# A five-stage image tower: last stage put in another order, shared clearing of semaphores, other setup of both attentions

### What is the reference?

```python
h = tok_ref(x, learnable_weights)                     # 16 x 256 x 256: weighted sum of 3 channels
h = concatenate([cls_tok, h], axis=1)                 # 16 x 257 x 256
h = h + attention0(layernorm(h))                      # 16 heads, 4 key heads, rotary positions
h = h + experts(layernorm(h))                         # 4 experts, the best 2 for each row
h = h + attention1(layernorm(h))                      # 16 heads, causal, a slope for each head
h = h + bit_ffn(layernorm(h))

def bitlinear(x, w):                                  # in bit_ffn: gate, up (256 -> 1024), down (1024 -> 256)
    scale = 1 / clip(mean(abs(w)), 1e-5)
    wq = clip(round(w * scale), -1, 1) / scale
    s = 127 / clip(max(abs(x), axis=-1), 1e-5)
    xq = clip(round(x * s), -128, 127) / s
    return xq @ wq
# bit_ffn(x) = bitlinear(silu(bitlinear(x, wg)) * bitlinear(x, wu), wd)
```

### What was edited?

The CLS keys `KBA` are cleared by one transfer from a zeroed row instead of by memsets on VectorE and GpSimd. In the second attention the bias rows are made on VectorE ahead of the expert rows, on top of the constant key rows, and key stacks are then plain copies. Semaphores are cleared by five engines, a fifth each. In the last stage the normalised tiles come ahead of the weight sums; scales are taken for tiles 0 to 2, 3 to 17 and 18 to 32, and the third weight's levels follow the first product; each step turns the input of tile k + 1 directly after the gate and up products; the rounding of the input goes from ScalarE to GpSimd; the loops are unrolled; each tile is stored once it is added.

```diff
...
         with self.nc.Block() as block:
+            fifth = lambda i: self.sems[i::5]
+
             @block.sync
             def _(sp):
-                for sem in self.sems:
+                for sem in fifth(0):
                     sp.sem_clear(sem)
+
+            @block.gpsimd
...
         def _(sp):
+            sp.dma_start(ID[:], ident).then_inc(id_in, 16)
...
-                sp.wait_ge(k_zero, 1)
-                sp.wait_ge(bias_step, 6)
+                sp.wait_ge(bias_step, 8)
                 for par in range(2):
                     for row, part in enumerate((AH, AL)):
                         a = 64 * par + 48 + row
                         sp.dma_start(AUG[a:a + 1, :, :], part[:, par, :]).then_inc(aug_in, 16)
+            sp.wait_ge(zk, 1)
+            sp.dma_start(KBA[:].rearrange("p b q c -> p b (q c)"), ZK[:].rearrange("p (b c) -> p b c", b=1).broadcast_to([P, B, NPAIR * P])).then_inc(kba_zero, 16)
...
-                pool.memset(AUG[:], 0.0).then_inc(k_zero, 1)
...
             pool.memset(MP[:], 0.0).then_inc(mp0, 1)
-            pool.wait_ge(f_in, NFIRST)
+            pool.wait_ge(id_in, 16)
...
-                pool.memset(KBA[:, B // 2:], 0.0).then_inc(k_zero, 1)
...
+            def bias_rows():
+
+                steps = [0]
+
+                def link(ins):
+                    steps[0] += 1
+                    ins.then_inc(bias_step, 1)
+                    dve.wait_ge(bias_step, steps[0])
+                dve.wait_ge(f_in, NFIRST)
+                link(nc.vector.memset(AUG[:, :, KEY:KEY + 1], 0.0))
+                link(nc.vector.tensor_copy(AUG[:, :, 0:KEY], ROWK[:].rearrange("p (a t) -> p a t", a=1).broadcast_to([P, NPAIR, KEY])))
+                for par in range(2):
+                    link(nc.vector.tensor_scalar(AF[:, par], POS[0:NPAIR], SLC[:, par:par + 1], None, ALU.mult))
+                    link(nc.vector.tensor_copy(AH[:, par], AF[:, par]))
+                    link(nc.vector.tensor_tensor(AL[:, par], AF[:, par], AH[:, par], ALU.subtract))
+
             def key_rows(k):
-                rows = ROWK[:].rearrange("p (a t) -> p a t", a=1).broadcast_to([P, KP, KEY])
                 if causal:
                     dve.wait_ge(aug_in, 64)
-                    nc.vector.tensor_tensor(KS[:, k], AUG[:, :, 0:KEY], rows, ALU.add).then_inc(stacks, 1)
+                    nc.vector.tensor_copy(KS[:, k], AUG[:, :, 0:KEY]).then_inc(stacks, 1)
                 else:
-                    nc.vector.tensor_copy(KS[:, k], rows).then_inc(stacks, 1)
+                    nc.vector.tensor_copy(KS[:, k], ROWK[:].rearrange("p (a t) -> p a t", a=1).broadcast_to([P, KP, KEY])).then_inc(stacks, 1)
 
...
-                nc.vector.memset(KBA[:, 0:B // 2], 0.0).then_inc(setup, 1)
...
-                dve.wait_ge(k_zero, 2)
-                dve.wait_ge(setup, SETUP_C + (5 if causal else 6))
+                if not causal:
+                    dve.wait_ge(k_zero, 1)
+                dve.wait_ge(kba_zero, 16)
+                dve.wait_ge(setup, SETUP_C + (4 if causal else 5))
...
                 if n == -3:
+                    nc.vector.memset(ZK[:], 0.0).then_inc(zk, 1)
                     if causal:
...
+        XPARTS = [slice(0, 3), slice(3, 18), slice(18, NT)]
...
+            for k in range(NT + 3):
+                step(k)
...
+            for t in range(NT):
+                sp.wait_ge(yd, t + 1)
+                if t == CLS:
+                    sp.dma_start(out[:, 0, :], H[0:B, CLS, :]).then_inc(out_done, 16)
+                else:
+                    first = 1 + (t % 2) * P
+                    sp.dma_start(out[t // 2, first:first + P, :], H[:, t, :]).then_inc(out_done, 16)
+            sp.wait_ge(out_done, 16 * NT)
...
+            def x_integers(t):
+                par = t % 2
+                group = 0 if t < 3 else 1 if t < 18 else 2
+                pool.wait_ge(q1, 5 * group + 5)
+                after(pool, xi, t - 1)
+                pool.tensor_scalar(XR[:, par], XA[:, t], XS[:, t:t + 1], MAGIC, ALU.mult, ALU.add).then_inc(xr, 1)
...
+            def step(k):
+                if live(k + 2):
+                    x_integers(k + 2)
...
-            def x_round(t, par):
-                after(act, xi, t - 1)
-                nc.scalar.activation(XR[:, par], XA[:, t], ACT.Copy, scale=XS[:, bass.ds(t, 1)], bias=MAGIC).then_inc(xr, 1)
...
+            def step(k):
                 if live(k):
-                    act.wait_ge(gate, k + 1)
-                    after(act, u, k)
-                    nc.scalar.activation(SG[:], PG[:].rearrange("p a f -> p (a f)"), ACT.Silu, scale=XG[:, 0, bass.ds(k, 1)]).then_inc(sg, 1)
+                    silu(k)
+                if live(k + 1):
+                    turn_x(k + 1)
                 if live(k - 1):
-                    act.wait_ge(q2, 5 * (k - 1) + 4)
-                    after(act, ui, k - 2)
-                    nc.scalar.activation(UR[:, other], U[:, other], ACT.Copy, scale=Q2[:, other, 3:4], bias=MAGIC).then_inc(ur, 1)
+                    u_round(k - 1)
                 if live(k - 2):
-                    act.wait_ge(up_, k - 1)
-                    after(act, yf, k - 3)
-                    nc.scalar.activation(UT[:, par], PT[:], ACT.Copy).then_inc(ut, 1)
-                if live(k + 1):
-                    turn_x(k + 1, other)
-                if live(k + 2):
-                    x_round(k + 2, par)
-
-            act.wait_ge(q1, 5)
-            x_round(0, 0)
-            x_round(1, 1)
-            turn_x(0, 0)
-            slots(step)(act)
+                    turn_u(k - 2)
...
+                    if t == 0:
+                        pe.wait_ge(wq, 2 * m + 2)
...
+                if t == 0:
+                    pe.wait_ge(wq, 6)
...
+            def step(k):
                 if live(k):
-                    gate_up(k, par)
+                    gate_up(k)
+                if live(k + 1):
+                    turn_x(k + 1)
                 if live(k - 3):
-                    down(k - 3, other)
+                    down(k - 3)
                 if live(k - 2):
-                    turn_u(k - 2, par)
-                if live(k + 1):
-                    turn_x(k + 1, other)
-
-            turn_x(0, 0)
-            pe.wait_ge(wq, 3 + 3 * 2)
-            slots(step)(pe)
+                    turn_u(k - 2)
...
+            for i in range(NT):
+                ins = nc.vector.tensor_scalar(XA[:, i], H[:, i, :], st.MEAN[:, i:i + 1], st.RSTD[:, i:i + 1], ALU.subtract, ALU.mult)
+                if i == 2 or i == NT - 1:
+                    ins.then_inc(xa, 1)
+
+            def x_scales(g):
+
+                t = XPARTS[g]
+                dve.wait_ge(xa, 1 if g == 0 else 2)
+                nc.vector.tensor_reduce(XM[:, t], XA[:, t], AX.X, ALU.max, apply_absolute_value=True).then_inc(q1, 1)
+                dve.wait_ge(q1, 5 * g + 1)
+                nc.vector.tensor_scalar(XW[:, t], XM[:, t], 1e-5, 1.0 / 127.0, ALU.max, ALU.mult).then_inc(q1, 1)
+                dve.wait_ge(q1, 5 * g + 2)
+                nc.vector.reciprocal(XS[:, t], XW[:, t]).then_inc(q1, 1)
+                for m in range(2):
+                    nc.vector.tensor_scalar(XG[:, m, t], XW[:, t], WMEAN[:, m:m + 1], None, ALU.mult).then_inc(q1, 1)
+
+            def weight_levels(m):
+
+                dve.wait_ge(wr, m + 1)
+                nc.vector.tensor_scalar(RAW[:, m], RAW[:, m], MAGIC, 1.0, ALU.subtract, ALU.min).then_inc(wq, 1)
+                dve.wait_ge(wq, 2 * m + 1)
+                nc.vector.tensor_scalar(WQ[:, m], RAW[:, m], -1.0, None, ALU.max).then_inc(wq, 1)
 
             dve.wait_ge(wtot, 1)
-            link(nc.vector.tensor_scalar(WMEAN[:, 0:3], PM[:, 0:3], 1.0 / (D * F), 1e-5, ALU.mult, ALU.max))
-            link(nc.vector.reciprocal(WINV[:, 0:3], WMEAN[:, 0:3]))
-            link(nc.vector.tensor_scalar(WMEAN[:, 0:3], WMEAN[:, 0:3], 1.0 / 127.0, None, ALU.mult))
-            with dve.Fori(0, GRPS) as m:
-                for t in range(GT):
-                    i = m * GT + t
-                    ins = nc.vector.tensor_scalar(XA[:, i], H[:, i, :], st.MEAN[:, bass.ds(i, 1)], st.RSTD[:, bass.ds(i, 1)], ALU.subtract, ALU.mult)
-                ins.then_inc(xa, 1)
-            dve.wait_ge(xa, GRPS)
-            nc.vector.tensor_reduce(XM[:], XA[:], AX.X, ALU.max, apply_absolute_value=True).then_inc(q1, 1)
-
-            dve.wait_ge(q1, 1)
-            nc.vector.tensor_scalar(XM[:], XM[:], 1e-5, None, ALU.max).then_inc(q1, 1)
-            dve.wait_ge(q1, 2)
-            nc.vector.reciprocal(XS[:], XM[:]).then_inc(q1, 1)
-            for m in range(2):
-                ins = nc.vector.tensor_scalar(XG[:, m], XM[:], WMEAN[:, m:m + 1], None, ALU.mult)
-            ins.then_inc(q1, 1)
-            dve.wait_ge(q1, 4)
-            nc.vector.tensor_scalar(XS[:], XS[:], 127.0, None, ALU.mult).then_inc(q1, 1)
-            for m in range(3):
-                dve.wait_ge(wr, m + 1)
```

(171 more changed lines are left out.)

20 lines of the change are left out of this document (5 added, 15 removed).

### What did one profiled run look like?

One profiled execution on the slowest core, in us unless ns is written; L12 is line 12 of the kernel. 1 busy time (PEld: TensorE's weight loads), 2 busy tenths in 40 slices (PEclk: granted clock), 3 DMA queues, 4 the chain that ended last, 5 costly groups with the idle time before them and its releaser, 6 DMA issues. The chain is left out here.

```text
span 2177.0 us, 49014 instructions
## 1 busy us (share of the span) xinstructions
PE 1733.3 (80%) x17474; PEld 1300.3 (60%) x17475; DVE 1244.9 (57%) x2473; ACT 1036.5 (48%) x1558; POOL 531.5 (24%) x525
## 2 busy tenths in 40 slices
PE   8999927999997710599999999992499999943774
PEld 6888814566654610488888888882255666521442
DVE  5888856787874252133333333332867777528774
ACT  6776624666663122233333333331166666434774
POOL 3333332222220047200000000004534343102552
PEclk9999957999998555799999999996699999976998
DMA  8400020111110135110010010002122222110002
GB/s 283 149 2 2 2 70 25 33 30 33 29 34 4 44 130 183 54 40 29 29 39 29 29 39 29 29 30 75 45 74 64 74 61 66 37 60 0 1 0 77
DMA packets 109079, 112.25 MB, mean 52 GB/s; under 512 B 15472, under 2 KB 100992, under 8 KB 108672
## 3 DMA queue, kind: packets, MB, share of 16 engines
q1 hardware_dynamic: 102656, 93.32, 13.7%
q0 software_dynamic: 6272, 16.85, 2.5%
HBM read 56.03 MB, written 31.53 MB: 40 GB/s over the span
## 5 line engine op out<-in xcount | busy, mean ns | idle before, releaser
L1707 DVE TENSOR_REDUCE at_MX<-at_BANKS 128x4 f32<-128x1024 f32 (+1 forms) x224 | 267.6, 1219 | 103.2 <-PE at_BANKS L1301 103.2
L2282 DVE SCALAR_TENSOR_TENSOR moe_XN<-moe_P,moe_XN 128x512 f32<-128x512 f32 x144 | 99.6, 692 | 359.7 <-PE moe_P L2146 359.7
L1077 ACT ACTIVATE at_PT<-at_BANKS 128x1024 f32<-128x1024 f32 (+1 forms) x256 | 227.0, 916 | 161.6 <-PE at_BANKS L1334 159.0
L2062 ACT ACTIVATE moe_XN<-moe_P 128x512 f32<-128x512 f32 x144 | 85.9, 597 | 325.0 <-PE moe_P L2146 325.0
L2159 PE MATMUL moe_PY<-moe_W2H,moe_XN 128*128 x1152 | 200.2, 273 | 2.3 <-DVE moe_XN L2286 2.3
L2146 PE MATMUL moe_P<-moe_XN,moe_W1H 128*128 128x256 f16 x1152 | 197.7, 274 | 3.2 <-DVE moe_XN L2275 1.5
L2146 PE MATMUL moe_P<-moe_XN,moe_W3H 128*128 128x256 f16 x1152 | 196.8, 273 | 0.0
L2146 PE MATMUL moe_P<-moe_XN,moe_W1L 128*128 128x256 f16 x576 | 157.6, 274 | 0.0
L2146 PE MATMUL moe_P<-moe_XN,moe_W3L 128*128 128x256 f16 x576 | 157.1, 273 | 0.0
L2159 PE MATMUL moe_PY<-moe_W2L,moe_XN 128*128 x576 | 157.0, 273 | 0.0
L864 POOL DMA_INDIRECT at_YG<-moe_ys,SLOTI x2 | 1.7, 854 | 603.2 <-POOLq L66 602.9
(11 more groups left out here) (391 smaller groups left out, 4267.7 us busy)
## 6 DMA issues: line engine op xcount, KB each, us to landing
tok_X<-in_x SPq DMA_DIRECT2D x48, 256.0 KB, 3.7
moe_RAW<-in_w SPq DMA_DIRECT2D x12, 1024.0 KB, 6.3
moe_xs<-tok_ZERO SPq DMA_DIRECT2D x36, 256.0 KB, 2.6
moe_XG<-moe_xs SPq DMA_DIRECT2D x36, 256.0 KB, 2.8
moe_ys<-moe_YB SPq DMA_DIRECT2D x36, 256.0 KB, 2.2
at_QS<-at_RH SPq DMA_DIRECT2D x128, 32.0 KB
at_QS<-at_RH SPq DMA_DIRECT2D x64, 64.0 KB
at_KS<-at_RKH SPq DMA_DIRECT2D x64, 64.0 KB
```

Source lines behind the costliest of these rows:

```text
L1077: nc.scalar.activation(PT[:, p % 4, :, 0:w_], slots.at(f"T{p}")[:, :, 0:w_], ACT.Exp, scale=SCALE).then_inc(pt, 1)
L1707: nc.vector.tensor_reduce(out, src, AX.X, ALU.max).then_inc(mx, 1)
L2062: nc.scalar.activation(SG[:, fp % 2], P13[:, fp % 2], ACT.Silu, scale=1.0 / WS).then_inc(sg, 1)
L2282: nc.vector.scalar_tensor_tensor(out=GF[:, fp % 2], in0=P13[:, 2 + fp % 2], scalar=1.0 / WS, in1=SG[:, fp % 2], op0=ALU.mult, op1=ALU.mult ...
```

### How long did it take before?

| | before |
|---|---|
| median of 3 runs | 2173.76 us (2173.15 to 2177.06) |
| profiled execution | 2178.81 us, its span 2177.0 us |
| TensorE busy | 1733.3 us (80% of the span) |
| VectorE busy | 1244.9 us (57%) |
| ScalarE busy | 1036.5 us (48%) |
| GpSimd busy | 531.5 us (24%) |
| granted TensorE clock, mean over the span | 0.898 |
| last stage up to its first product on VectorE, 1946 to 1993 us | TensorE busy 4.29, VectorE 31.09, ScalarE 16.92 us of 47 |
| last stage, steady part, 1993 to 2157 us | TensorE busy 113.45, VectorE 118.41, ScalarE 123.02, GpSimd 80.77 us of 164 |
| store and last clearing, 2157 to 2177 us | VectorE busy 0.30 us of 20, DMA engines 64% busy |

### What was predicted before the run?

The last stage was taken to decide most, through VectorE's idle setup and TensorE's wait each tile. Savings of 57 there, 12 and 3 in the attentions and about 7 for clearing sum to 79 us: 2095 us, 8 in 10 between 2070 and 2122.

### Did it help?

| | before | after |
|---|---|---|
| median in the comparison (4 runs each) | 2175.41 us (2173.15 to 2179.23) | 2089.46 us (2086.45 to 2093.6) |
| profiled execution | 2178.81 us, span 2177.0 us | 2093.6 us, span 2091.7 us |
| granted TensorE clock, mean over the span | 0.898 | 0.908 |

The account below looks back on a forecast made before the run.

Parts of the forecast that it names:

- 57 in the last stage: Last stage: about 10 us net from its setup, about 33 from the steady loop, 14 from the stores at the end.
- Steady tile: Last stage's loop: without TensorE's 1.37 us wait for the turned tile, 3.8 us a tile instead of 4.84, saving about 33.
- Setup of the last stage: Ahead of the loop: first product near 1970 instead of 1992.60 us, some 13 us deferred into the loop, about 10 net.
- The end: Stores and clearing behind the last tile: of 14.37 us some 4 or 5 remain, 14 saved.
- Second attention: Its setup: bias rows prepared early and key clearing given to a transfer free about 12 us on VectorE.
- First attention: Its setup: rows prepared early and key clearing given to a transfer should free 3 us.
- the danger: Both attentions: the 4 MB of zeros hold up the stacks queued behind them, about 17 us each; slower had chance 0.03.
- Clearing: Between stages: semaphores cleared on five engines instead of one save about 7 us over the stages.
- The strongest way to a slower kernel: Zeros delay both attentions, unrolled streams starve TensorE, tile stays 4.84 us or more: about 2185 us; slower had chance 0.03.

### Why was the prediction right in its direction and its mechanism, and which terms were off?

The main cause: the kernel became faster by 87 us, 2175.41 to 2089.46 us, because the last stage lost its waits. With the last stage of the change alone, in the kernel before, the time fell to 2112.21 us, 69 of the 87 us. Within that stage the largest part, 31 us by the ratios, is the place of one operation. Turning the next input tile right behind the gate and up products, instead of at the end of the step, lets the gate product find its tile ready: with the turning alone put back at the end, the changed kernel took 2125.12 us, its tile 4.61 us instead of 3.58, and TensorE waited 1.28 us before every gate product again.

The prediction said 2095 us, from a sum of 79 us (57 in the last stage, 12 and 3 in the attentions, 7 for clearing). The median came out 6 us below that. Terms missed on both sides, so part of this closeness is luck:

- **Steady tile, 3.8 us expected, about 33 us over 33 tiles.** The mechanism was right, the size a little low. A tile, 4.78 us on average before, takes 3.59 us in the long run (96.9 us for the last 27 tiles). Over the 32 steps between first and last product that is 32 x (4.78 - 3.59) = 38 us. The prediction gave the pipeline 0.33 us of loss over the 3.47 us that the old tile keeps without its wait; it was 0.12.
- **Setup of the last stage, "nets about 10 us".** This term was mis-sized: the new order is worth 4 to 6 us. The new order makes the normalised tiles ahead of the weight sums and puts the third weight's levels and the scales of tiles 3 to 32 off into the loop. With the old order on VectorE put back alone, the changed kernel took 2096.91 us, 3 us more by the ratios, and its last stage 169.0 us, beside 163.3 to 165.0 us in three traces with the new order. The first product did come 21.9 us sooner after the stage's start, as forecast (25.18 against 47.04 us; the forecast was 22 to 23). But 3.9 of these needed no new order: with the old one put back it came 43.14 us after the start. TensorE's program, which the change also altered, starts the gate product there as soon as the first weight's levels are ready (1965.78 us), while VectorE ends the last ones at 1970.4 us. And the work put off cost 14.1 us between the first and the last product (126.56 against 112.46 us; forecast 13), nearly all of it in the first five tiles (29.65 against 16.14 us). So work put off on an engine that is nearly full in the loop (VectorE busy 87%) was paid for later, in full. An estimate from these rows: of the 18.0 us that the order brings ahead of the first product, the tiles put into the wait give about 10 (10.71 us of tiles, less 0.9 us by which the weight sums came later), the work put off about 8, and it costs 14 later. The gain would then be all from the waiting time that the tiles fill; the tiles moved and nothing deferred was not tried.
- **The end, 14 us saved.** It was 16.8: 2.9 us remain behind the last addition where 19.7 stood, not 4 or 5.
- **Second attention, about 12 us.** By the runs it was 8 to 10: with its old setup put back the kernel took 2099.73 us, 9.6 us more than with the first attention's put back. In the traces TensorE's first products with the CLS keys, behind all waits of the setup, come about 12 us sooner (58.9 to 60.9 us behind the first request for expert rows, against 71.4 to 72.0), so the forecast is not refuted. VectorE's wait of 9.53 us for the bias rows, the addition of 5.09 us and the operation stretched to 7.44 us are gone as forecast, but VectorE now waits 10.22 us for expert rows. That the 4 MB of zeros delay those rows is possible, but not tried.
- **First attention, 3 us.** The times can't tell this from nothing: with its old setup put back the kernel took 2090.09 us, 1 us more by the ratios, within the intervals. In the traces TensorE's first products with the CLS keys come 3 us sooner after the stage's start (37.3 to 38.3 us against 40.5 to 41.0), and the whole stage scatters by more than that. What the prediction named as the danger, zeros in front of other transfers, happened there in small. A 4 KB write behind the zeros landed after 11.0 us instead of 1.3, and the query stacks left 0.9 us sooner after the stage's start, though they were ready 6.1 us sooner. That the wait for this write kept them back is read from the trace; an order without that wait was not tried.
- **Clearing, about 7 us.** Alone it gave 2171.35 against 2180.4 us, about 10 by the ratio with an interval of 6 to 14; the gaps at the four stage boundaries shrank by 8.5 us together in the traces.

The strongest way to a slower kernel was zeros that hold up both attentions by 17 us each and a steady tile that stays at 4.84 us, 2185 us in all. With the savings that it leaves untouched (10, 14 and 7 us) these terms add up to 2174 + 34 - 31 = 2177 us; the rest would need a still longer tile. Neither came: the tile took 3.59 us, and TensorE's first products with the CLS keys came sooner in both attentions, by 3 and about 12 us.

### What carries over to other kernels?

In a pipeline in which no engine is full (69 to 75% busy in the steady part before, 87 to 89% after), look first for the small operation that the next step's first product waits for, and put it ahead of the larger work of its step: here one place was worth 31 us, with the rest of the change in place. Before you count the gain of putting work off, ask whether the engine that takes it up later has room; if not, the gain is the idle time that gets filled, and what is put off can cost more there than it saved. When you hand a large clearing to a transfer, look for a small transfer behind it that something waits for; the trace shows such a wait here, but what another order would give was not measured.

### What did the runs show of the hardware?

- A VectorE operation on two columns took 7.44 us while GpSimd cleared 128 x 8192 elements for 6.94 us, and 0.16 us once the clearing had gone to a transfer; with the old setup of the second attention put back it took 7.43 us again. The Trainium skill, in "SBUF — State Buffer", section "Who interferes with whom", says that VectorE and GpSimd share a port pair by an exclusive lock; the trace agrees, since the small operation ended with the clearing (1527.59 + 7.44 = 1535.03 beside 1528.02 + 6.94 = 1534.96 us).
- In the first attention a transfer of 4 KB on SyncE's queue landed after 11.0 us behind 4 MB, and after 1.3 us without them. By the Trainium skill, "DMA: Bandwidth & Descriptors", section "Queues, rings and completion order", each DMA engine takes its descriptors in the order of the ring; the trace agrees, as the small write landed about when the zeros were through (298.91 + 11.0 = 309.9 beside 309.7 us).
- Clearing a stage's semaphores on one engine left VectorE idle for 5.27 and 5.71 us before the experts and the last stage, and on five engines for 2.54 and 2.90 us: half, not a fifth.
